# Two sparse experts layers hand their scattered results to the next attention's projections, which load and add them batch by batch

**Profiler page.** One profiled execution on the slowest core, in us unless ns is written; L12 is line 12 of the kernel. 1 busy time (PEld: TensorE's weight loads), 2 busy tenths in 40 slices (PEclk: granted clock), 3 DMA queues, 4 the chain that ended last, 5 costly groups with the idle time before them and its releaser, 6 DMA issues. The chain is left out here.

```text
span 2283.2 us, 33681 instructions
## 1 busy us (share of the span) xinstructions
PE 1838.5 (81%) x10612; PEld 1128.0 (49%) x10612; DVE 1515.5 (66%) x4126; ACT 1001.8 (44%) x2347; POOL 633.2 (28%) x968
## 2 busy tenths in 40 slices
PE   7598599489978976677768993763999889999898
PEld 3354466255544553333334552432333367877788
DVE  5666644756756767799986655327789665666655
ACT  3255143146644534455532441332477634444343
POOL 0242264111124300588853320762011010000110
PEclk8699699668988987799986995896699889999999
DMA  9321111331223200000023211123211000000000
GB/s 360 92 66 37 45 42 34 92 103 47 57 57 87 51 1 1 0 0 1 0 73 95 52 30 30 46 77 128 82 47 47 32 25 1 2 1 1 1 1 20
DMA packets 78349, 112.20 MB, mean 49 GB/s; under 512 B 14304, under 2 KB 48672, under 8 KB 77024
## 3 DMA queue, kind: packets, MB, share of 16 engines
q1 hardware_dynamic: 42608, 62.82, 8.4%
q0 software_dynamic: 34944, 46.68, 8.2%
q10 hardware_dynamic: 624, 0.54, 0.1%
HBM read 76.05 MB, written 38.49 MB: 50 GB/s over the span
## 5 line engine op out<-in xcount | busy, mean ns | idle before, releaser
L1044 DVE TENSOR_REDUCE m<-banks 128x1 f32<-128x512 f32 (+3 forms) x512 | 272.5, 584 | 92.7 <-PE banks L1208 53.9
L1176 ACT ACTIVATE p<-banks 128x512 f32<-128x512 f32 (+3 forms) x512 | 233.9, 523 | 97.4 <-PE banks L1254 53.1
L1484 DVE TENSOR_REDUCE m<-banks 128x2 f32<-128x308 f32 x384 | 166.6, 475 | 127.4 <-PE banks L1808 72.0
L1206 PE MATMUL banks<-K,Qf 32*128 32x512 f32 (+2 forms) x512 | 180.9, 513 | 14.3 <-PEq L366 9.3
L3746 PE MATMUL banks<-hc,w_start 128*128 128x512 f32 x256 | 126.6, 617 | 45.6 <-POOL hc L3682 45.6
L1252 PE MATMUL banks<-Q,K 32*128 32x512 f32 (+2 forms) x512 | 151.2, 490 | 14.7 <-ACT p L1176 12.9
L1752 ACT ACTIVATE p<-banks 128x512 f32<-128x512 f32 x240 | 132.4, 598 | 61.6 <-PE banks L1859 41.0
L3682 POOL TENSOR_TENSOR hc<-sh,cb 128x1024 f32<-128x1024 f32 x64 | 153.1, 2392 | 18.5 <-ACT cb L3705 9.4
L452 PE MATMUL banks<-w_start,xn 128*128 128x128 f32 x192 | 44.8, 389 | 138.5 <-PEq L366 45.9
L3649 DVE TENSOR_TENSOR_SCAN sh<-banks,dbx 128x512 f32<-128x512 f32 x128 | 149.5, 1210 | 2.1
L2162 ACT ACTIVATE p<-banks,negm 128x154 f32<-128x154 f32 x256 | 95.9, 389 | 119.1 <-DVE negm L2055 119.1
(11 more groups left out here) (477 smaller groups left out, 4486.3 us busy)
## 6 DMA issues: line engine op xcount, KB each, us to landing
Qf<-stack_q_plain POOLq DMA_DIRECT2D x48, 256.0 KB, 3.0
Qf<-stack_q_masked POOLq DMA_DIRECT2D x32, 256.0 KB, 3.0
K<-stack_k_self POOLq DMA_DIRECT2D x32, 256.0 KB, 3.1
w_ffn<-ffn_dram SPq DMA_DIRECT2D x1, 6144.0 KB, 35.6
stack_q_plain<-q_hi SPq DMA_DIRECT2D x24, 256.0 KB, 3.0
stack_q_masked<-q_hi SPq DMA_DIRECT2D x16, 256.0 KB, 2.9
back<-results SPq DMA_DIRECT2D x16, 256.0 KB, 4.9
stack_k_self<-k_hi SPq DMA_DIRECT2D x16, 256.0 KB, 3.6
```

Source lines behind the costliest of these rows:

```text
L1044: ins = dve.reduce_max(k.m[:, t, h:h + 1], bank[:, 0:(t + 1) * P if k.kind == "page" else S], AX)
L1176: nc.scalar.activation(k.p[:, x % PBUFS, q0:S], score_banks[x % 3][:, q0:S], ACT.Exp).then_inc(sem("exp_done"), 1)
L1206: last = pe.matmul(bank[:, 0:width], k.Qf[rows, n % k.nq, t * P:(t + 1) * P], k.K[rows, n % k.nks, 0:width], start=True, stop=True)
L1484: dve.reduce_max(k.m[:, t:t + 2, h], first_banks[c % 3][:].rearrange("p (a k) -> p a k", a=2)[:, :, 0:S2], AX).then_inc(sem("max_done"), 1)
```

**Starting point.**

- time, median of 3 (lowest to highest): 2283.3 us (2282.39 to 2293.39)
- the profiled execution: its own time, its span: 2284.98 us, 2283.2 us
- busy: TensorE, weight loads, VectorE, ScalarE, GpSimd: 81%, 49%, 66%, 44%, 28% of the span
- mean granted TensorE clock: 0.867

**Task.**

```python
x = x + _L0_ffn_ref(_layernorm(x, axis=-1), L0_ffn_router_w, L0_ffn_gate_w, L0_ffn_up_w, L0_ffn_down_w)
x = x + _L1_attn_ref(_layernorm(x, axis=-1), L1_attn_wq, L1_attn_w_down, L1_attn_wk_up, L1_attn_wv_up, L1_attn_wo)
...
x = x + _L2_ffn_ref(_layernorm(x, axis=-1), L2_ffn_router_w, L2_ffn_router_b, L2_ffn_temperature, L2_ffn_wg, L2_ffn_wp, L2_ffn_wo)
x = x + _L3_attn_ref(_layernorm(x, axis=-1), L3_attn_ln_gamma, L3_attn_ln_beta, L3_attn_w_qkv, L3_attn_w_out)

# experts, layer 2 (layer 0 is alike, with silu and a softmax router)
topk_vals, topk_idx = jax.lax.top_k(gates, K)                      # K = 2 of 8 experts
gathered = jnp.take_along_axis(all_out, topk_idx[..., None], axis=2)
expert_out = jnp.sum(gathered * topk_gates[..., None], axis=2)
return x + expert_out

# layer 1, projections of the self attention (16 heads of 8, rotary positions)
q = (x @ wq).reshape(B, T, H, D)
lat = x @ w_down
k = (lat @ wk_up).reshape(B, T, H, D)
v = (lat @ wv_up).reshape(B, T, H, D)
q = _apply_rope(q, cos, sin)
k = _apply_rope(k, cos, sin)
```

**Patch.** Loading and adding the results moves out of the experts block into `narrow_project`, by a new class `Fetch`. The experts block ends with the last scatter issued. In `narrow_project` SyncE waits for the scatters and loads the results through two buffers instead of four, so the loads of batches 2 and 3 wait until batches 0 and 1 have been added; VectorE adds and norms batch b in one go (`norm(b)`), two batches ahead of the rotations, and no batch comes normed from the block before (`early = 0`). The result buffers `sy` of the slots are placed in `xnT_all`. The class also has a second way, in which slot results are stored unordered and gathered by an indirect DMA; both layers are called with `scattered` true, so it does not run. The diff, cut to its core:

```diff
@@ narrow_project @@
-def narrow_project(net, k, pre, scale, sb):
+def narrow_project(net, k, pre, scale, sb, fetch):
...
-    early = net.normed
+    early = 0
...
             def norm(b):
                 lo, hi = b * QT, (b + 1) * QT
+                fetch.add(dve, ch, b)
                 if page:
                     ch.link(vector_layernorm_of(dve, ch, net.x, n, lo, hi))
                 else:
@@ -817,15 +824,25 @@
                     dve.tensor_tensor(full[:, b % 2, i], turned[:, 0, :], turned[:, 1, :], ALU.add).then_inc(sem(f"{name}_full"), 1)
                     dve.wait_ge(sem(f"{name}_full"), b + 1)
 
-            lead = early + 1 if early else 2
-            for b in range(early, lead):
+            def low_parts(b):
+                for i, (name, hi, lo) in enumerate(sides):
+                    at = slice(b * S, (b + 1) * S)
+                    dve.wait_ge(sem(f"{name}_high"), b + 1)
+                    dve.tensor_tensor(lo[:, at], full[:, b % slots, i], hi[:, at].bitcast(F32), ALU.subtract).then_inc(sem(f"{name}_parts"), 1)
+
+            lead = 2
+            for b in range(lead):
                 norm(b)
             for b in range(B):
                 if page:
                     rotate(b)
-                if lead + b < B:
-                    norm(lead + b)
-            dve.wait_ge(sem("xn_ready"), B - early)
+                elif not fetch.scattered:
+                    low_parts(b)
+                if b + lead < B:
+                    norm(b + lead)
+            dve.wait_ge(sem("xn_ready"), B)
+            if not page and not fetch.scattered:
+                dve.wait_ge(sem("k_parts"), B)
...
+            if not fetch.scattered:
+                fetch.gather(pool, 0)
             for b in range(B):
+                if not fetch.scattered and b + 1 < B:
+                    fetch.gather(pool, b + 1)
                 at = slice(b * S, (b + 1) * S)
-                for i, (name, hi, lo) in enumerate(sides):
+                for i, (name, hi, lo) in enumerate(sides if page or fetch.scattered else ()):
                     pool.wait_ge(sem(f"{name}_high"), b + 1)
                     nc.gpsimd.tensor_tensor(lo[:, at], full[:, b % slots, i], hi[:, at].bitcast(F32), ALU.subtract).then_inc(sem(f"{name}_parts"), 1)
-                if b == 2:
+                if b == (2 if fetch.scattered else B - 1):
                     pool.wait_ge(net.stacked_sem[0], net.stacked[0] + 16 * 6)
                     for m in range(2):
...
         def _(sp):
+            if fetch.scattered:
+                fetch.load(sp)
             for b in range(B):
 
                 sp.wait_ge(net.stacked_sem[b], net.stacked[b])
@@ -2401,7 +2424,7 @@
...
-        self.y = sb("sy", [P, YS, P])
-        self.back = sb("back", [P, B, 2, QT, P])
+        self.y = net.xnT_all[:, 0:YS * P].rearrange("p (s d) -> p s d", d=P)
+
+
+class Fetch:
+
+
+    def __init__(self, net, sb, scattered):
+        self.net, self.scattered = net, scattered
+        self.back = sb("back", [P, 2, 2, QT, P])
+        self.pairs_at = net.results[PAIRS:PAIRS + PICKED * P].rearrange("(i t b p) d -> b p i t d", i=2, b=B, p=P)
+        self.counts = list(net.back if scattered else net.picked)
+        self.sems = net.back_sem if scattered else net.picked_sem
+        self.landed = 16 * 2 if scattered else 16 * 2 * QT
+        for b in range(B):
+            if scattered:
+                net.back[b] += self.landed
+            else:
+                net.picked[b] += self.landed
+
+    def load(self, sp):
+        net = self.net
+        for i in range(YS):
+            sp.wait_ge(net.result_sem[i], net.result[i])
+        for b in range(B):
+            if b >= 2:
+                sp.wait_ge(net.sem("x_added"), b - 1)
+            for i in range(2):
+                sp.dma_start(self.back[:, b % 2, i], self.pairs_at[b][:, i]).then_inc(self.sems[b], 16)
+
+    def gather(self, pool, b):
+        net = self.net
+        if b == 0:
+            for i in range(YS):
+                pool.wait_ge(net.stored_sem[i], net.slot_stored[i])
+        if b >= 2:
+            pool.wait_ge(net.sem("x_added"), b - 1)
+        for i in range(2):
+            for t in range(QT):
+                j = B * QT * i + B * t + b
+                pool.indirect_dma_start(self.back[:, b % 2, i, t, :], None, net.slot_results, bass.IndirectOffsetOnAxis(net.pos_i[:, j:j + 1], 0)).then_inc(self.sems[b], 16)
+
+    def add(self, dve, ch, b):
+        net = self.net
+        x = x_of(net, b)
+        dve.wait_ge(self.sems[b], self.counts[b] + self.landed)
+        for i in range(2):
+            for t in range(QT):
+                last = dve.scalar_tensor_tensor(x[:, t, :], self.back[:, b % 2, i, t, :], net.scale[:, i, B * t + b:B * t + b + 1], x[:, t, :], ALU.mult, ALU.add)
+            if i == 0:
+                ch.link(last)
+        last.then_inc(net.sem("x_added"), 1)
+        dve.wait_ge(net.sem("x_added"), b + 1)
@@ sparse_block @@
-def sparse_block(net, k, route, weight, table, hidden, ahead, constants, store=None):
+def sparse_block(net, k, route, weight, table, hidden, scattered, constants):
...
-            for s in range(FULL_SLOTS - YS, FULL_SLOTS):
-                sp.wait_ge(net.result_sem[s % YS], kept(s))
-            for b in range(B):
-                for i in range(2):
-                    sp.dma_start(k.back[:, b, i], pairs_at[b][:, i]).then_inc(net.back_sem[b], 16)
-            if store is None:
-                return
-            out, done = store
-            for b in range(B):
-                sp.wait_ge(sem("x_added"), b + 1)
-                sp.dma_start(out[:, b * QT:(b + 1) * QT, :], x_of(net, b)).then_inc(done, 16)
-            sp.wait_ge(done, 16 * B)
+            if not scattered:
+                for s in range(FULL_SLOTS):
+                    sp.wait_ge(sem("y_taken"), s + 1)
+                    sp.dma_start(net.slot_results[s * P:(s + 1) * P, :], k.y[:, s % YS, :]).then_inc(net.stored_sem[s % YS], 16)
...
-            def add_back(b):
-                x = x_of(net, b)
-                dve.wait_ge(net.back_sem[b], net.back[b] + 16 * 2)
-                for i in range(2):
-                    for t in range(QT):
-                        last = dve.scalar_tensor_tensor(x[:, t, :], k.back[:, b, i, t, :], r.scale[:, i, B * t + b:B * t + b + 1], x[:, t, :], ALU.mult, ALU.add)
-                    if i == 0:
-                        ch.link(last)
-                last.then_inc(sem("x_added"), 1)
-                dve.wait_ge(sem("x_added"), b + 1)
 
...
             for s in range(FULL_SLOTS - 2, FULL_SLOTS):
                 take_result(s)
-            for b in range(B):
-                add_back(b)
-                if b < ahead:
-                    for i in range(DOUBLE_PIECES if relu else PIECES):
-                        if relu:
-                            vector_double_piece(dve, ch, net, b * QT, (b + 1) * QT, i)
-                        else:
-                            vector_norm_piece(dve, ch, net.x, n, b * QT, (b + 1) * QT, i)
...
-    net.normed = ahead
+        if scattered:
@@ program @@
-            sparse_experts(stack, sb, "silu", route_mean, "f0_router", 512, 3)
+            sparse_experts(stack, sb, "silu", route_mean, "f0_router", 512, True)
         ffn0_room.close()
 
-        narrow_attention("a1", "page", False)
+        narrow_attention("a1", "page", False, True)
         cross_attention("x1", "add")
         with nc.Block() as block:
...
-            sparse_experts(stack, sb, "relu", route_sinkhorn, "f2_router", 256, 2)
+            sparse_experts(stack, sb, "relu", route_sinkhorn, "f2_router", 256, True)
         ffn2_room.close()
 
         place_and_load(late_room, "wide", WIDE)
-        narrow_attention("a3", None, False)
+        narrow_attention("a3", None, False, True)
         place_and_load(late_room, "ffn3", FFN3)
```

More of the change, by code:

```diff
@@ L320, in __init__ @@
         self.results = nc.dram_tensor("results", (PAIRS + PICKED * P, P), F32, kind="Internal").ap()
+        self.slot_results = nc.dram_tensor("slot_results", (FULL_SLOTS * P, P), F32, kind="Internal").ap()
         self.rows_sem = nc.alloc_semaphore("rows_stored")
@@ L325, in __init__ @@
         self.back_sem = [nc.alloc_semaphore(f"fetched{b}") for b in range(B)]
+        self.stored_sem = [nc.alloc_semaphore(f"slot_stored{i}") for i in range(YS)]
+        self.picked_sem = [nc.alloc_semaphore(f"picked{b}") for b in range(B)]
+        self.slot_stored, self.picked = [0] * YS, [0] * B
+        self.scale = self.sb("scale", [P, 2, B * QT])
+        self.pos_i = self.sb("pos_i", [P, PICKED], I32)
         self.gathered, self.result, self.back = [0] * XGS, [0] * YS, [0] * B
@@ L2403, in __init__ @@
         self.temp = sb("temp", [P, 1])
-        self.scale = sb("scale", [P, 2, n])
+        self.scale = net.scale
         if rows:
@@ L3023, in __init__ @@
         self.pos = sb("pos", [P, PICKED])
-        self.pos_i = sb("pos_i", [P, PICKED], I32)
+        self.pos_i = net.pos_i
```

(35 more changed lines are left out.)

**Estimate beforehand.** VectorE's chain of adds and norms was taken to set the end around the change. Layer 1's -3 us and layer 3's +4.5 us summed to +1.5 us; predicted time 2284.5 us, range 2275 to 2293.

**Effect.** The edit cost 1.0% of the run time.

| | before | after |
|---|---|---|
| time, median (lowest to highest), 5 runs each | 2283.3 us (2277.16 to 2293.39) | 2311.4 us (2305.94 to 2315.12) |
| ratio after to before, 95% interval | | 1.0101 (1.0071 to 1.0130) |
| the profiled execution: span, mean granted clock | 2283.2 us, 0.867 | 2309.5 us, 0.859 |

What follows compares the result with a forecast made beforehand.

Steps and rivals of the forecast that it cites:

- its own sum of +1.5 us: Whole kernel: -3 us in layer 1 plus 4.5 us in layer 3, called no measurable change.
- the first add of layer 1: Layer 1's projections: adds and norms were counted from 402.5 us, the start they had before the change.
- the barriers: Layer 3: the barriers, 2 us, leave the chain; without the wide table's delay the layer would gain 1.5 us.
- The queue: Layer 3: wide table's load, 9.0 us, issued ahead on the same queue; batch 0 lands some 6 us later.
- Layer 1's rounds: Layer 1: TensorE starts batch 0 before later batches are added; last rotation at 451, gain 3 us, at most 6.
- The head start in the earlier rounds: Layer 1: TensorE starts on batch 0 at about 409.8 us instead of 427.71.
- Four adds and norms and two rotations: Layer 1: from 402.5 they end at about 440 us, or 441 to 443 with waits for keys.
- The way from there to the last rotation: Layer 1, last batch: 6.5 us from the last norm's end, or up to 13 at the lower clock.
- VectorE's chain in layer 3: Layer 3: adds and norms, 10.4 us a batch, pace the block and none of that chain goes away.

**Why the prediction was wrong.**

Point by point, the forecast being no measurable change (2284.5 us, range 2275 to 2293; its own sum of +1.5 us gives 2284.8), the outcome 2311.4 us, slower by 1.0%. The two stretches compared run from the last slot's copy, the last work of the experts, to the first work of the next attention:

- **The main cause, missed: the barrier in front of the moved loads waits for GpSimd's drain.** The forecast let the first add of layer 1 begin at the same moment as before, 402.5 us, and gave the barriers back as a small gain. Before the change, SyncE issued the results' loads inside the experts block, 2.89 and 3.63 us behind the last slot's copy, and the block's closing barrier fell behind VectorE's adds and norms. GpSimd's drain (its DRAIN instruction ahead of that barrier, 7.64 and 8.38 us) was there already, hidden under them. With loads and adds in the next block nothing is left to hide it: the issue came 8.93 and 10.45 us behind the last copy. That is 6.0 + 6.8 = 12.9 us of the 21.0 us that the two changed stretches lost; 0.8 of it is the short block that issues the wide table's load, now also ahead of the results' loads. The forecast had put this whole term at nothing. With scatters made to end early (part of the results not carried over) the gap from the last copy to the issue fell to 1.5 and 2.3 us and the stretches by 7.2 and 7.6 us, which is a little more than the drain costs, since that kernel doesn't wait for the last scatters to land either. It is the drain and not the barrier in itself: there the barrier closed 1.1 us behind the last copy.
- **The queue, right.** The forecast said that the load of the wide table (2632 KB), issued just ahead on SyncE's queue, would hold the results of layer 3 back by 6 us. The first add came 9.96 us behind the issue instead of 3.91; with the table issued behind them, 3.75. On this the Trainium skill, DMA: Bandwidth & Descriptors, section "Queues, rings and completion order", says that each DMA engine consumes the descriptors of one ring in order; the trace agrees: the four loads of 256 KB took 9.1 us to land behind the 2632 KB and 3.7 ahead of them. Layer 3 without the longer gap from copy to issue lost 11.17 - 6.82 = 4.35 us, and 4.5 were forecast.
- **Layer 1's rounds, wrong in sign.** A gain of 3 us was forecast, since TensorE starts on batch 0 while later batches are still being added. It did start early, but from the first add to the attention it took 64.1 us instead of 60.3, a loss of 3.8. TensorE waited for VectorE in each round and fell to the lower of its two clocks (granted 0.61 to 0.67 of 2.4 GHz on average in the last two rounds, 1.0 and 0.89 before). The last batch's part, which nothing hides, then took 19.82 us instead of 15.23. With extra matmuls ahead of the last turn, which kept the clock up, it took 15.10 us. With fewer of them ahead of the first, third and fourth turns, and two ahead of the second, first add to last turn took 42.70 us instead of 44.28. The clock so cost 4.7 and 1.6 us, each shown in a run of its own. The head start in the earlier rounds was eaten by VectorE's chain: first add to last turn 44.28 us instead of 45.07. The forecast had seen the parts and sized them too small. Four adds and norms and two rotations were to take 37.5 us, up to 40.5 with waits for keys; they took 44.3, with one wait of 2.9 us for keys and one batch's adds at 4.21 us instead of 2.31. The way from there to the last rotation was put at 6.5 to 13 us and took 12.1, near its slow end, while the forecast's end time used the middle.
- **VectorE's chain in layer 3, right.** It was said to lose nothing but the barriers, 1.5 us: from the first add to the last turn it took 48.22 us instead of 49.59. But the barriers weren't gone; they stood ahead of the results' loads, with the drain.

The sum by rows: drain and barrier 12.9, queue 6.05, layer 1's rounds and clock 3.8, layer 3's chain and end -1.7, together 21.0 us. The forecast had 0, 6, -3 and -1.5 for them. The rest of the difference, 5.3 us of the 26.3 us between the profiled spans, lies outside the two stretches, and no run here explains it.

**What to carry to other kernels.**

Before work is moved across a barrier, look up what each engine still does between its last useful instruction and the barrier, above all GpSimd behind indirect DMAs, and ask what has been hiding it. Here a load that waited only for its own data became one that waits for every engine. Then ask what stands ahead of the moved DMA in its new place in the queue. And waits of TensorE can be paid twice: here the rounds that waited 4.3 to 7.6 us for VectorE were followed by work at a granted clock of 0.61 to 0.67.

**What the runs showed that was not expected.**

- GpSimd's drain behind scatters took 7.64 us in layer 0 and 8.4 us in layer 2, within 0.02 us the same before and after. The results had landed long before its end: before the change SyncE's wait for all of them was over at 398.6 us, the drain at 403.7. The record's length misleads, since it begins while GpSimd still works off indirect DMAs. Counted from the end of the last indirect DMA it ended 6.5 and 6.4 us later in both kernels. With the last 16 slots' scatters moved ahead or left out, the record took 14.7 and 10.5 us and still ended 6.4 us behind the last scatter in layer 0 and 5.8 us behind the last gather in layer 2. What it waits for in this time is not settled.
- TensorE's clock stayed low after the work was back: in the run with 11, 0, 12 and 8 extra matmuls ahead of layer 1's four turns the first batch's work ran at the full clock, TensorE then waited 2.4 us for VectorE, and the next turn took 1.11 us instead of 0.60; from there to 435 us, about 10 us, the granted clock was 0.50 to 0.53, though TensorE was busy. In the run with 10, 2, 7 and 4 of them the waits ahead of the second and third turns were 1.4 and 1.6 us, and the clock stayed at 0.97 to 1.00.
- While GpSimd formed the low parts, VectorE's eight adds of a batch took 4.21 us instead of 2.31. In the kernel after, it was layer 1's third batch. In the run with 11, 0, 12 and 8 extra matmuls GpSimd's work came behind the third batch's adds and beside the fourth's: now the third's took 2.31 us and the fourth's 4.21. In the run with 10, 2, 7 and 4 of them it ran beside both, and both took 4.21.
